# Message selections of a graph layer made four at a time instead of one at a time

**Profiler page.** The page is one execution under the profiler, slowest core; times in us unless marked ns, Lnnn a source line. Parts: engine busy times, 40 slices in busy tenths (PEclk is TensorE's granted clock), DMA queues, the critical chain, the costliest instruction groups (busy, mean ns, idle before and its releaser), DMA issues.

```text
span 1290.1 us, 19995 instructions
## 1 busy us (share of the span) xinstructions
PE 998.9 (77%) x4350; PEld 730.3 (57%) x4351; DVE 860.6 (67%) x2574; ACT 570.3 (44%) x1550; POOL 706.0 (55%) x677
## 2 busy tenths in 40 slices
PE   0798899798996888988878787754299999998500
PEld 0586677566764666766656565353166666665300
DVE  7978598776889797988868787656623332232185
ACT  0876554444545365665644454011133333333173
POOL 0000788877878777777777777605134444444212
PEclk9999999899999898999989999655589999999855
DMA  5031333335343335444465664531155666655442
GB/s 199 34 111 62 106 99 106 88 105 106 99 114 104 106 105 107 119 146 124 150 121 183 178 187 123 86 129 41 37 168 193 194 188 189 183 191 158 145 147 68
DMA packets 98000, 164.42 MB, mean 127 GB/s; under 512 B 13939, under 2 KB 66269, under 8 KB 97810
## 3 DMA queue, kind: packets, MB, share of 16 engines
q0 software_dynamic: 30720, 83.93, 24.5%
q1 hardware_dynamic: 67218, 79.78, 19.0%
HBM read 138.96 MB, written 24.70 MB: 127 GB/s over the span
## 4 chain that ended last, share of the span: by engine, by line
PE 41%; DVE 16%; issue 12%; DMA 12%; POOL 11%; DVEq 4%; ACT 3%; SPq 0%; ACTq 0%; POOLq 0%
POOL g L408 10%; PE bank L1530 8%; PE bank L1515 7%; DMA g<-support,idxw 7%; PE bank L1361 6%; PE bank L1325 6%; DMA gx<-xn,gi 2%; DVE xa L907 2%; PE bank L1301 2%; PE bank L1522 2%; PE bank L1476 1%; DVE sel L838 1%; PE bank L1506 1%; PE bank L1295 1%; DVE O L763 1%
## 5 line engine op out<-in xcount | busy, mean ns | idle before, releaser
L408 POOL DMA_INDIRECT g<-support,idxw x512 | 546.4, 1067 | 284.4 <-DVE idxw L835 142.4
L1361 PE MATMUL bank<-g,sel 128*128 128x256 f32 x1024 | 326.1, 414 | 96.6 <-DMA g<-support,idxw 83.5
L1361 PEld LDWEIGHTS bank<-g,sel 128*128 128x128 f32 x1024 | 183.4, 198 | 186.7 <-DMA g<-support,idxw 140.4
L1325 PE MATMUL bank<-OV,L 128*128 128x256 f32 x832 | 242.9, 393 | 21.4 <-ACT OV L484 17.1
L907 DVE TENSOR_TENSOR xa<-xa,bank 128x256 f32 x512 | 211.9, 414 | 63.7 <-PE bank L1361 50.3
L1325 PEld LDWEIGHTS bank<-OV,L 128*128 128x128 f32 x832 | 160.2, 196 | 53.6 <-ACT OV L484 26.4
L838 DVE TENSOR_SCALAR sel<-cs,win 128x128 f32<-128x128 f32 x512 | 174.2, 357 | 8.7 <-issue 7.8
L482 ACT ACTIVATE OV<-O,wt 128x128 f32<-128x128 f32 x421 | 161.8, 390 | 32.6 <-DVE O L763 32.4
L484 ACT ACTIVATE OV<-O,eid 128x128 f32<-128x128 f32 x389 | 151.3, 389 | 0.0
L422 POOL DMA_INDIRECT y_rows<-yo,si x64 | 63.2, 987 | 138.9 <-DVE gi L1185 100.8
L605 ACT ACTIVATE hT<-bank,b1s 128x128 f32<-128x128 f32 x256 | 73.0, 368 | 120.6 <-PE bank L1522 120.6
(11 more groups left out here) (233 smaller groups left out, 1285.7 us busy)
## 6 DMA issues: line engine op xcount, KB each, us to landing
w2s<-in_w SPq DMA_DIRECT2D x64, 512.0 KB, 3.8
g<-support,idxw POOLq DMA_INDIRECT x512, 3.1
w1s<-in_w SPq DMA_DIRECT2D x16, 512.0 KB
mr<-mixrec SPq DMA_DIRECT2D x25, 256.0 KB
w1s<-y_rows SPq DMA_DIRECT2D x4, 1280.0 KB, 10.9
mixrec<-qT SPq DMA_DIRECT2D x25, 128.0 KB, 2.0
xn<-u SPq DMA_DIRECT2D x5, 640.0 KB, 3.3
mixrec<-xr SPq DMA_DIRECT2D x12, 256.0 KB, 2.2
```

Source lines behind the costliest of these rows:

```text
L408: pool.indirect_dma_start(out=g[:, j, :], out_offset=None, in_=support[:, :], in_offset=bass.IndirectOffsetOnAxis(ap=idxw[:, j:j + 1], axi ...
L1325: mm(bsort[:, 0:2 * P], L[:, j, :], OV[:, j, :, :].rearrange("p a b -> p (a b)"), start=False, stop=False, skip_group_check=True).then_inc ...
L1361: mm(region(turn, k), sel[:, k, :], g[:, k, :], start=True, stop=True).then_inc(s["message_product"], 1)
```

**Old kernel.**

- time, median of 3 runs: 1283.67 us (1283.5 to 1288.55)
- the profiled execution's own time: 1291.89 us
- its span: 1290.1 us
- messages worked off (first to last `sel` product): 141 to 839 us
- TensorE matmul / VectorE / GpSimd / ScalarE busy: 998.9 / 860.6 / 706.0 / 570.3 us
- granted TensorE clock, mean: 0.904

**Computes.**

```python
xn = _layernorm(x, axis=-1)
# _L0_gnn_ref(xn, src, dst, edge_weight, weight, b):
support = xn @ weight                              # (3125, 256)
msgs = support[edge_col] * edge_val[:, None]       # 53125 messages
out = jax.ops.segment_sum(msgs, edge_row, num_segments=N_NODES) + b
...
x = x + gnn + mix(xn)          # mix: linear attention, layer norm, MLP, layer norm
x = x + ffn(_layernorm(x))     # ffn: top-2 of 16 experts, layer norm
```

**Change tried.** The 512 selections were each one operation, which compares a row of column numbers with a per-partition value and multiplies by another per-partition value. Now one comparison for four messages writes zeros and ones into `sel` (128x512), and one multiplication puts in the weights; both read two SBUF tensors, one of them broadcast. A new semaphore `compared` orders the two. The selections of the second half of a turn are made in steps 0 to 3, and those of the next turn's first half in steps 10, 11, 13 and 14. TensorE waits for the group of four instead of the single selection, and a comparison waits for the product that last read its part of `sel`.

```diff
--- before.py
+++ after.py
@@ -211,7 +211,7 @@
                  "edge_table_cleared ones_set bucket_counts counts_product tile_buckets buckets_product onehot_buckets buckets_known places_done "
                  "x_stats x_deviation x_normed biases_added kv_done support_stored onehot_edges onehot_valued onehot_columns "
                  "x_transposed xT_copied support_product support_copied kq_product v_product v_copied "
-                 "chunk_sorted records_ready window_ready indices_ready selections mix_record_in mix_product "
+                 "chunk_sorted records_ready window_ready indices_ready compared selections mix_record_in mix_product "
                  "mix_denominator mix_reciprocal mix_quotient mix_bn1 mix_bn2 mix_stats1 mix_deviations "
                  "mix_scales mix_shift mix_normed mix_transposed mix_x1T mix_h_product mix_gelu mix_y_product "
                  "mix_stats2 mix_added r_stats r_deviation r_normed r_transposed r_rows_stored r_counts "
@@ -834,8 +834,15 @@
                 after(dve, "message_product", turn * U + (q + 1) * QU - 1 - U)
                 v.tensor_copy(idxw[:, q * QU:(q + 1) * QU], reci[:, 2, ds(at * U + q * QU, QU)]).then_inc(s["indices_ready"], 1)
 
-            def select(k):
-                TS(sel[:, k, :], iota, win[:, 1, k:k + 1], win[:, 0, k:k + 1], ALU.is_equal, ALU.mult).then_inc(s["selections"], 1)
+            def compare(turn, q):
+                after(dve, "message_product", turn * U + (q + 1) * QU - 1 - U)
+                TTo(sel[:, q * QU:(q + 1) * QU, :], iota.unsqueeze(1).broadcast_to([P, QU, P]),
+                    win[:, 1, q * QU:(q + 1) * QU].unsqueeze(2).broadcast_to([P, QU, P]), ALU.is_equal).then_inc(s["compared"], 1)
+
+            def select(turn, q):
+                after(dve, "compared", 4 * turn + q)
+                TTo(sel[:, q * QU:(q + 1) * QU, :], sel[:, q * QU:(q + 1) * QU, :],
+                    win[:, 0, q * QU:(q + 1) * QU].unsqueeze(2).broadcast_to([P, QU, P]), ALU.mult).then_inc(s["selections"], 1)
 
 
             den = bt[:, 0:264].rearrange("p (h c) -> p h c", h=2)
@@ -917,8 +924,10 @@
                                 f()
                     if k == 7 + late and start is not None:
                         dve.wait_ge(s["mix_bn1"], start + 1)
-                    if k < HU:
-                        select(k + HU)
+                    if k in (0, 2):
+                        compare(turn, 2 + k // 2)
+                    if k in (1, 3):
+                        select(turn, 2 + k // 2)
                     if sort_turn is not None and k in (0, 5):
                         onehot(*following(*following(sort_turn, k // 5)))
                     if k >= LAG:
@@ -932,7 +941,7 @@
                     if follow == "chunk" and k == HU + 1:
                         records(chunk)
                     if follow is not None and k == HU + 1:
-                        after(dve, "selections", turn * U + U - 1)
+                        after(dve, "selections", 4 * turn + 3)
                         window(then)
                         if follow == "chunk":
                             indices(turn + 1, 0, then)
@@ -941,12 +950,11 @@
                         indices(turn + 1, 0, then)
                     if follow is not None and k == 3 * QU + 1:
                         indices(turn + 1, 2, then)
-                    if follow is not None and k >= HU + 2:
-                        if k == HU + 2:
-                            after(dve, "window_ready", turn + 1)
-                            select(0)
-                            select(1)
-                        select(k - HU)
+                    if follow is not None and k in (HU + 2, HU + 5):
+                        after(dve, "window_ready", turn + 1)
+                        compare(turn + 1, 0 if k == HU + 2 else 1)
+                    if follow is not None and k in (HU + 3, HU + 6):
+                        select(turn + 1, 0 if k == HU + 3 else 1)
                     if start is not None:
                         for at_, f in ((2, start_0), (3, start_1), (4, start_2), (5, start_3), (6, start_4), (7, start_5)):
                             if k == at_ + late:
@@ -979,8 +987,10 @@
             for q in range(4):
                 indices(0, q, 0)
             after(dve, "window_ready", 0)
-            for k in range(HU):
-                select(k)
+            for q in range(2):
+                compare(0, q)
+            for q in range(2):
+                select(0, q)
             dve.load(regs[0:HU], btab[0:1, 0:HU])
             for t in range(FRONT):
                 kq_(t)
@@ -1355,7 +1365,7 @@
 
             def message(turn, k):
                 pe.wait_ge(s_g[k], 16 * turn + 16)
-                after(pe, "selections", turn * U + k)
+                after(pe, "selections", 4 * turn + k // QU)
                 if k % 2 == 0:
                     after(pe, "message_added", turn * U + k + 1 - (6 if isinstance(turn, int) and turn <= KV_TURN else 8))
                 mm(region(turn, k), sel[:, k, :], g[:, k, :], start=True, stop=True).then_inc(s["message_product"], 1)
```

**After the run.** New time over old: 1.0179, so slower.

The changed kernel takes 1307.74 us (median of 4 runs, 1305.85 to 1309.75) against 1283.59 us before (4 runs, 1279.27 to 1288.55). The ratio is 1.0179, with a 95% interval of 1.0152 to 1.0206. In a second comparison, with other runs of before, it took 1304.69 against 1290.27 us, a ratio of 1.012 (1.0089 to 1.0152). So it is slower by 14 to 24 us.

What follows compares the result with a forecast made beforehand. The prediction took GpSimd's gathers to bound the message stage. To 1283.67 us it added 36 us, from 33 to 46 us of gathers held by 256 new operations, some hidden behind waits for indices: 1320 us, range 1297 to 1352.

Steps and rivals of the forecast that it cites:

- Its cause: Message stage: VectorE operations reading two SBUF tensors hold back GpSimd gathers starting in their shadow; 33 to 46 us for 256.
- GpSimd sets the pace: Message stage, 450 to 550 us: 75 gathers, 77.45 us busy plus 22.5 us of issue, fill the 100 us.
- VectorE would neither gain nor lose: VectorE, message stage: 512 selections removed, 174.2 us; 256 operations of 0.68 us added, about 174 us too.
- the new waits and the new order cost nothing: VectorE's new waits, for an earlier product and for the comparison, are on things finished steps before; no time added.
- the cost of one new operation: Gather time lost on GpSimd to each of the 256 new VectorE operations: 0.13 to 0.18 us, together 33 to 46.
- Its formula: A 0.68 us comparison falling at random in a gather period of 1.26 us costs 0.68²/2.52 = 0.18 us.
- The lower price, 0.13 us: From gathers at 450 to 640 us: 7.3 us of excess over nine and a half turns, six one-hot comparisons each.
- the other holdings would stay as they were: Unstated in the sum: the new operations' cost was added with no change in gather excess beside existing one-hot comparisons.
- The strongest way to the other side: New operations, starting behind additions that follow gathers' landings, may miss the moments of holding; with fewer waits, 1280 us.
- Its other half: Selections, ready earlier in the turn, would take away a few waits; part of the case for 1280 us.

**Why the prediction was right, and where its sum was off.**

The prediction was 1320 us, slower, with 1297 to 1352 as its range; 1307.74 and 1304.69 us were measured, against 1283.59 and 1290.27 before. Its cause was the right one, and its size too large: 36 us were forecast, and 24 and 14 were measured.

- The main cause: each of the 256 new VectorE operations reads a second SBUF tensor, and a gather on GpSimd that starts in such an operation's shadow waits for its end. In the changed kernel 77 gathers were held in that way, for 24.3 us, and 88 for 27.3 us in another run. With operations at the same places, even a little longer (0.74 us), but each reading one tensor and writing its sum out (all four messages then get the first one's columns and weights), 97 gathers met one and lost 0.4 us together, and the gathers took 533.5 us in place of 557.9. With the operations made twice as long and half as many, the holding rose to 51.5 us and the kernel to 1328.45 us.
- That GpSimd sets the pace was right. In seven of the eight profiles the span was the gathers' busy time plus 742 to 747 us; the changed kernel's gathers took 557.9 us in place of 546.4, and its span 1304.0 in place of 1290.1.
- That VectorE would neither gain nor lose was wrong, without cost to the time. The selections' rows agree with it, 175.7 us in place of 174.2, but the records of neighbouring operations overlap, and VectorE as a whole was busy for 887.8 and 889.0 us in place of 860.6. The span less the gathers stayed at 746.1 and 744.0 us against 743.7. The mended estimate is by the time between two starts: 0.60 us for each new operation and 0.26 us for each old one.
- That the new waits and the new order cost nothing was right: one-message operations put at the new places, with the same waits for groups, gave a ratio to before of 0.9993 (0.9975 to 1.0011).
- The term that was mis-sized is the cost of one new operation. The prediction had 0.13 to 0.18 us, 33 to 46 us for 256; measured were 24.3 / 256 = 0.095 and 27.3 / 256 = 0.107 us. Its formula took the whole 0.68 us of the profile's row as time in which a gather is held. Operations over 512 and 1024 elements took 688 and 1218 ns, so 0.53 us of the 0.69 stream elements and the rest is fixed. A gather is held if the moment 0.13 us after its start falls behind that fixed part: within the first 0.155 us of a selection none of 45 gathers was held, behind it 74 of 77. With 0.53 us the same formula gives 0.53²/2.5 = 0.11 us, 29 us in all. For 512 two-tensor operations over 128 elements it gives 3.6 us, and 3.9 were seen in the kernel that had them.
- The lower price, 0.13 us, was close to the measured one in part by luck. It came from 7.3 us of excess over 57 one-hot comparisons of the sort, in a stretch of 190 us of one execution, with 0.96 us as the undisturbed gather and all excess put down to them. With 0.946 us the same 145 gathers have 11.1 us, of which 8.4 end with the 54 comparisons that the trace has there: 0.16 us each. Over the whole message stage the comparisons cost 0.22 us each in that execution and 0.12 and 0.11 in the changed kernel's two, near the 0.095 and 0.107 us of its new operations.
- The step that mattered among those that failed is a silent one: that the other holdings would stay as they were. The excess that ends with the sort's one-hot comparisons fell from 31.7 us to 17.1 and 15.6. So of 24 to 27 us some 15 came back, and the gathers grew by 11.5 and 14.2 us. Of the 31.7 us, 8.5 belong to seven gathers of 2.16 us, each held through both comparisons of a pair; neither profile of the changed kernel has one. With two-tensor selections of one message each, in the old order, there was none either, these holdings were 14.9 us, and the time was 1281.06 against 1289.03 us. What decides how the two engines meet is open. Open too is why the first comparison shows 24 us and the second 14. The profiled executions, 1291.89 us before and 1305.85 and 1306.47 after, account for 14 to 15 us; no execution of before near 1283 us was profiled, so what held fewer gathers there, if that is what it was, isn't shown.
- The strongest way to the other side, that the new operations would fall between the moments at which a gather can be held, was true in part: at random phase 256 operations with 0.53 us in 1.25 would meet 109 gathers, and 77 and 88 were held. Its other half, that earlier selections would take waits away, was not: the span less the gathers didn't fall (743.7 us before, 746.1 and 744.0 after).

By the Trainium skill's page "SBUF — State Buffer", section "Who interferes with whom", a VectorE instruction with two SBUF inputs contends with a GpSimd instruction that reads SBUF, and one with at most one SBUF input outside the two-port modes doesn't. The trace agrees with both halves: 23.6 us over 110 meetings against 0.4 us over 97. The same section reports a probe in which a two-tensor operation didn't stall a DMA issued by GpSimd; here such operations stall 77 and 88 of them. These are gathers, whose indices lie in SBUF, which would make them readers; no run here shows that reading apart.

**What to carry to other kernels.**

Where GpSimd issues indirect DMAs back to back and they set the pace, count the VectorE operations that stream a second SBUF operand, and weigh each by the square of its length: merging four short one-tensor operations into two long two-tensor ones made VectorE 27 us busier and held the gathers for 24 to 27 us, and merging eight held them for 51.5. A lengthened pacing instruction shows in the mean of its row (1067 to 1090 ns) and in the count per stretch, not in any wait. What short operations cost VectorE is read from the times between their starts or from its whole busy time, as the records of neighbours overlap. Before summing such a cost, check the streaming time against two rows of different size, and expect holdings by other operations to shift with the phase.

**What the runs showed of the hardware that had not been expected.**

- A gather is sensitive at one moment, 0.13 us after its start. One that began 0.21 us after a two-tensor operation of 0.68 us took 1.29 us. One that began 0.23 us before such an operation, so that the moment had passed, took its usual 0.95 us. One that began together with such an operation took 0.95 us too, and the operation 0.72 us in place of 0.68.
- A gather can be held through two operations that follow each other without a pause: seven in one profile took 2.16 us.
- The form with a per-partition value isn't free of it. Over 512 elements it took 0.49 us and held 56 gathers for 9.5 us; with its sum written out as well it took 0.74 us, and no gather's excess ended with it.
- Short two-tensor operations are cheap to the gathers: 512 of them over 128 elements cost 3.9 us, and 256 over 512 elements, twice the elements, cost 24 to 27.
